# Grouping the interleaved steps of the next batch at every second turn

**Profiler page.** The page is one execution under the profiler, slowest core; times in us unless marked ns, Lnnn a source line. Parts: engine busy times, 40 slices in busy tenths (PEclk is TensorE's granted clock), DMA queues, the critical chain, the costliest instruction groups (busy, mean ns, idle before and its releaser), DMA issues. The chain is left out here.

```text
span 5067.1 us, 80271 instructions
## 1 busy us (share of the span) xinstructions
PE 4815.2 (95%) x26864; PEld 2656.1 (52%) x26864; DVE 4325.2 (85%) x11040; ACT 2344.7 (46%) x5584; POOL 2262.2 (45%) x2311
## 2 busy tenths in 40 slices
PE   7889999999999999999999999999999999988999
PEld 4545554555545555455554555545555455544555
DVE  6848888888988889888898888888888988888887
ACT  2244444344443444534444344444444444455766
POOL 0004444444444444444444444444444444446776
PEclk9999999999999999999999999999999999999999
DMA  5447888888788888977889788897888978889999
GB/s 180 150 152 253 277 287 305 297 277 282 267 326 283 273 286 276 333 270 272 284 278 332 262 277 287 282 339 251 288 272 282 338 251 277 272 279 384 382 397 360
DMA packets 490804, 1446.79 MB, mean 286 GB/s; under 512 B 47380, under 2 KB 117404, under 8 KB 490140
## 3 DMA queue, kind: packets, MB, share of 16 engines
q0 software_dynamic: 331776, 1208.11, 68.3%
q1 hardware_dynamic: 158620, 233.55, 13.0%
HBM read 1309.08 MB, written 132.39 MB: 284 GB/s over the span
## 5 line engine op out<-in xcount | busy, mean ns | idle before, releaser
L883 POOL DMA_INDIRECT G<-table,IDX x2304 | 2261.3, 981 | 2765.5 <-DVE V L1566 2028.1
L902 PE MATMUL ps<-VT,s_wconv 128*128 128x512 f32 x4608 | 2250.5, 612 | 46.3 <-DVE R L1343 38.3
L1566 DVE SCALAR_TENSOR_TENSOR V<-G,WT,V 128x256 f32<-128x256 f32 x4320 | 1893.9, 479 | 115.8 <-DVE V L1566 4.1
L1283 ACT ACTIVATE VT<-ps 128x512 f32<-128x512 f32 x1152 | 686.4, 596 | 2206.4 <-PE ps L1122 2180.1
L902 PEld LDWEIGHTS ps<-VT,s_wconv 128*128 128x128 f32 x4608 | 815.7, 191 | 852.8 <-issue 813.4
L1553 DVE SCALAR_TENSOR_TENSOR V<-G,WT 128x256 f32<-128x256 f32 x2304 | 1010.8, 478 | 163.5 <-ACT G L1269 117.9
L1269 ACT ACTIVATE G<-G,WT 128x256 f32<-128x256 f32 x1872 | 851.3, 499 | 65.8 <-DMA G<-table,IDX 65.0
L1122 PEld LDWEIGHTS ps<-s_ident,V 128*128 128x128 f32 x4320 | 538.9, 142 | 649.3 <-issue 646.1
L1303 DVE TENSOR_TENSOR E<-ps,s_band 128x512 f32<-128x512 f32 x1024 | 648.8, 682 | 224.6 <-PE ps L964 143.4
L1122 PE MATMUL ps<-s_ident,V 128*128 128x128 f32 x4320 | 656.7, 275 | 47.4 <-DVE V L1566 46.9
L940 PE MATMUL ps<-XN,s_wqk 128*128 128x512 f32 x1024 | 487.6, 605 | 12.6 <-ACT XN L1182 11.9
(11 more groups left out here) (109 smaller groups left out, 2982.9 us busy)
## 6 DMA issues: line engine op xcount, KB each, us to landing
table<-E SPq DMA_DIRECT2D x256, 256.0 KB, 7.0
G<-table,IDX POOLq DMA_INDIRECT x2304
X<-in_x SPq DMA_DIRECT2D x64, 512.0 KB, 8.3
G<-in_x SPq DMA_DIRECT2D x56, 512.0 KB, 4.4
x<-X SPq DMA_DIRECT2D x56, 512.0 KB, 6.9
R<-x SPq DMA_DIRECT2D x56, 512.0 KB
out<-R SPq DMA_DIRECT2D x56, 512.0 KB, 6.6
out<-X SPq DMA_DIRECT2D x8, 512.0 KB, 7.6
```

The costliest lines, as they stand in the source:

```text
L883: e.indirect_dma_start(G[a % NG][:, :], None, T[b % 2], bass.IndirectOffsetOnAxis(ap=IDX[:, col:col + 1], axis=0)).then_inc(d_g[a % NG], 16)
L902: mm = e.matmul(CV[oh][:, :], s_wconv[:, h, t, oh * P:(oh + 1) * P], VT[U % 2][:, h, :], start=(t == 0 and h == 0), stop=(t == 8 and h == 1))
L1283: e.activation(VT[U % 2][:, :, 2 * P * pair:2 * P * (pair + 1)], BK[banks.place[use]][:, :].rearrange("p (h n) -> p h n", h=2), ACT.Copy). ...
L1566: e.scalar_tensor_tensor(vt[:, :], gt[:, q * C:(q + 1) * C], WT[:, col, q:q + 1], vt[:, :], ALU.mult, ALU.add).then_inc(lerp[q - 1], 1)
```

**Old kernel.**

| what | value |
|---|---|
| median time | 5063.07 us |
| time of the profiled execution | 5068.96 us |
| its span | 5067.1 us |
| PE (TensorE matmul) busy | 4815.2 us, 95% |
| DVE (VectorE) busy | 4325.2 us, 85% |
| ACT (ScalarE) busy | 2344.7 us, 46% |
| POOL (GpSimd) busy | 2262.2 us, 45% |
| mean granted TensorE clock | 0.988 |

**Computes.**

```python
# layer 0: local attention over 3x3 neighbours, mixed with kernels computed from q, k, v
qkv = einsum('oc,bchw->bohw', w_qkv, gn(x)); q, k, v = split(qkv, 3)
logits = einsum('bhdl,bhdkl->bhkl', q, k_patch)          # 9 neighbours, 4 heads
attn = softmax(logits, axis=2)
kernel = einsum('hkc,bhcl->bhkl', w_kg, cat) + b_kg
x = x + w_proj @ (alpha * sum_k kernel * v_patch + beta * sum_k attn * v_patch)
# layer 1: modulated deformable 3x3 convolution
om = conv3x3(gn(x), w_off) + b_off                       # 18 offsets, 9 masks per position
v = bilinear sample of gn(x) at 9 displaced positions (4 neighbours each), times sigmoid(mask)
x = x + einsum('bckhw,ock->bohw', v, w)
```

**Modification.** The calls of `fill` in the loop over pairs are made at every second place only: after an odd pair's turn step and between an even pair's lerp and the turn that follows. The limit of one call is doubled. The points n of the calls that stay are unchanged (1, 4, 5, 8, 9, 12, ...), as are the weights and the empty steps. Each call before stood one point behind the one ahead of it; now the distances are 3 and 1 in turn. On each engine the order is now: three points of front steps, lerp of even pair e, one point of front steps, turn e-1, lerp e+1, turn e, and again.

```diff
+def gap(m):
+    return m % 2 == 1
...
-            while done < lead + n * pace // (4 * UNITS) and step < BURST * pace // (4 * UNITS):
+            while done < lead + n * pace // (4 * UNITS) and step < 2 * BURST * pace // (4 * UNITS):
...
         for m in range(PAIRS):
             steps.append(("lerp", b, m))
-            done = fill(2 * m + 1, done)
+            if gap(m - 1):
+                done = fill(2 * m + 1, done)
             steps.append(("turn", b, m - 1))
             if m > 0:
                 steps.append(("gather", b, 2 * (m - 1) + NG, 2 * m + NG))
             scale(m + 2)
-            done = fill(2 * m + 2, done)
+            if gap(m):
+                done = fill(2 * m + 2, done)
```

**Estimate beforehand.** TensorE was taken as the bound (busy 619.05 of 640 us); stalls of 37 us plus 14 us in norm chains, less some 25 us at residuals and lerps, summed to about +26 us, 5089 us; predicted 5087 us, range 5035 to 5150.

**Effect.** New time over old: 1.0377, so slower.

The changed kernel takes 5256.42 us (median of 8 runs, 5251.13 to 5260.59) against 5065.49 us (8 runs); the ratio is 1.0377, with a 95% interval of 1.0366 to 1.0389. That is 191 us longer. The profiled execution has a span of 5259.2 us against 5067.1. In its first 400 us TensorE is idle for 65.4 us; in the kernel before it is 68.3 us, which is 17% of that stretch. So the loss lies behind it.

What follows compares the result with a forecast made beforehand.

Steps and rivals of the forecast that it cites:

- Lerps are buffered three pairs deep, so turns should rarely starve: At TensorE's turns: most of the 32.9 us waiting on VectorE's lerps was expected to stay or shrink.
- the mean (1.8 us of VectorE's work in a group): In the grouped front steps: three quarters of two pairs' front work together, 1.8 us of VectorE and 2.5 us of TensorE.
- The wait of the convolution on the residual changes sides: At the convolution after the residual's addition: first half saves some 20 us, second half may lose as much.
- 25 us taken off the sum for residuals and lerps: At the residual and lerp waits: some 25 us saved, subtracted from the expected stalls.
- One extra stall of 1 us in two thirds of the chunks, 37 us: Inside groups, at dependent steps across engines: about 1 us extra in two thirds of 56 chunks with a front, 37 us.
- 14 us in norm chains: In the front's norm chains: 2 us extra in each of seven, 14 us.

**Why the prediction was wrong.**

The forecast was 5087 us, in a range from 5035 to 5150; the kernel took 5256.4 us, 191 us more than before.

**Main cause.** The change left too little other work between steps of one engine and the steps of another that need their results. In what follows a lerp is VectorE's sum for a pair of tiles, a turn is TensorE's half convolution and transposes for such a pair, and front steps are the small steps of the next batch that are laid between them. After the change TensorE is idle for 153 us more in the seven batches that have front steps beside them, and these batches are 185 of the 191 us longer; nearly all the rest of the 185 us is that the same matmuls took longer (busy 4144.8 us instead of 4111.3) at a lower granted clock. 95 us of the new idle time is at turns whose transposes wait for VectorE's lerps (45 us before, 140 after), 34 us at the convolution that waits for the residual's addition (39, 73), 34 us at the products for q and k that wait for ScalarE's normalised input (7, 41), and 10 us less elsewhere. All three are places where one engine hands over to another, and where more front steps, or a turn, stood between giver and taker until they were grouped. Grouping does it, not the limit: the doubled limit alone took 5063.7 us against 5063.2, the grouping with the old limit 5249.7 us.

**The step that failed: "Lerps are buffered three pairs deep, so turns should rarely starve", with the 32.9 us of waits on lerps expected to stay or shrink.** The wait was 121.7 us in the same stretch. Three pairs of buffers bound how far VectorE may run ahead; they do not say that it is ahead. VectorE goes through its steps in order, so an even lerp begins when VectorE has passed the whole large group, in which it also waits for TensorE's products. The forecast took the mean (1.8 us of VectorE's work in a group). The even turns that waited had 3.4 us of work and 1.87 us of waiting ahead of their lerp on average. The median time from the end of an even lerp to its transposes fell from 4.05 to 1.54 us, and 58 of 360 even turns waited for longer than 0.2 us; the odd ones have 4.95 us, and none waited.

**The wait of the convolution on the residual changes sides, with some 20 us saved on the first half and as much lost on the second.** The sides were right, the size wrong. The first half's wait fell from 38.3 to 8.6 us, but the second half's rose from nothing to 64.2 us, and TensorE's idle time before the convolution from 39 to 73 us. Between the addition of the second half and the convolution that needs it TensorE now has one turn and no front steps. With every turn one pair later, the first half is the one that stands so close, and the whole wait, 98.9 us, is found there.

**25 us taken off the sum for residuals and lerps.** This term had no ground even in the forecast's own words, since the residual was to lose as much as it saved; without it the sum would have been some 5114 us. Measured, the two cost 34 and 95 us more. These 129 us in place of -25 us are most of the error.

**One extra stall of 1 us in two thirds of the chunks, 37 us, and 14 us in norm chains.** These 51 us were twice what front steps lost, 24 us, and the place was another. TensorE's idle time at front steps other than the products for q and k fell by 10 us, and at the products of the norm chains it rose by about 1 us; the loss, 34 us, was at the products for q and k. Their input takes ScalarE 1.5 us just ahead of them. Where a turn stands between the two, TensorE never waited for it; that was so in 41 of 54 chunks before and in 21 after. On TensorE, which has no part in a lerp, all front steps of two pairs stand together, and not three quarters of them as the forecast had it. In one timeline of the changed kernel:

```profile
2616.51 1.25 PE L972 MATMUL ps<-QB,KP 64*128 64x64 f32 x12
...
2617.97 1.51 ACT L1190 ACTIVATE XN<-X,gn 128x512 f32<-128x512 f32 x2
...
2619.52 0.70 PE L948 MATMUL ps<-XN,s_wqk 128*128 128x512 f32 x1 [1.76 <-ACT XN L1190]
```

**Left out: the clock.** With the longer waits the granted clock was at its lower level for longer: 259 us at 1.2 GHz instead of 119. The page of the profile shows 38.5 us more of busy time for the same matmuls, a cost for which the forecast had no term. The Trainium skill, "TensorE: Matmul & The Clock Gate", section "HAM oscillation — how this bites in real kernels", tells of a kernel in which waits that come back again and again throttle the clock each time, and counts as penalty the throttled time times the share of the clock withheld. The trace agrees that there is more time at the low clock where there are more long waits (66 waits of over 2 us instead of 29); by that count 140 us more would be a penalty of 70 us, an estimate from the page's rule. Measured as longer matmuls are 38.5 us, and that number decides here.

**How far the cause is shown.** The runs show that grouping alone makes the loss. They also show that the waits at turns come from the short distance between lerp and turn: with the even lerp put ahead of the group, or with every turn one pair later, they fell from 140 us to 30 and 16 us. But the kernel was only 37 and 33 us faster (5219.4 and 5223.2 us), since other waits came up: for ScalarE's scaling and at front steps in the one, for free lerp buffers in the other. An ungrouped kernel with turns one pair later takes 5116.3 us itself, so there grouping costs 107 us; with eight lerp buffers in both, 5196.6 against 5078.3 us, it costs 118 us. I read this as some 70 to 85 us of the 191 that hang on the lerp's distance to its turn, and some 107 to 118 us that stay whatever that distance is, with (eight buffers) 54 us of TensorE's idle time at the residual, 40 us at the products for q and k and 13 us at turns. For the residual and for these products the distance is read from where the waits stand and where they do not; that they, and the time, would be won back if their steps were spaced again was not tried. How much of the remainder is the clock's alone stays open, since no run holds the clock while the waits are there.

**What to carry to other kernels.**

Where engines go in order through one list, other work between the giver and the taker is what hides a hand-over. A change that keeps every step and every amount of work, but puts it in larger groups, takes that distance from each hand-over that was held apart by alternation: here the summed weight of the front steps from a lerp to its turn went from 29 to 10 for every second pair, and 3.8% were lost with that and the shorter distances at the residual and at q and k, though the mean weight from lerp to turn fell only to 24. So look at the smallest distance and at the longest burst of the engine that gives, not at means or at the depth of the buffers; and count a repair as one only when the time falls, since taking 110 to 124 us of waits at turns away by moving a step gave 33 to 37 us.

**What was unexpected of the hardware.**

TensorE is still busy for 92% of the changed kernel's span, and yet it was granted only half its speed for 259 of 5259 us, among waits of a few microseconds; a single convolution matmul took 1223 ns at most, against 592 ns as the rule. With the changes of order, time at the low clock and idle time roughly went together: 119 and 135 us of low clock in the ungrouped orders with turns later, 227 to 263 us in all those with groups at every second turn. The kernel with one group of front steps per turn lies between, with 175 us.
